# Handing the row maxima over per half batch, with the exponentials six steps behind, four fills off the Vector engine, own memory for the normed tile, and the context load issued by the Scalar engine

## The chip, the cores and the metric

The kernel runs on one core of a Trainium2 chip. A core has a matrix engine (PE; PEld is its weight load), a Vector engine (DVE), a Scalar engine (ACT), a GpSimd engine (POOL) and a Sync engine (SP) that issues most DMAs here. Every engine works through its own list of instructions in order; they meet through semaphores. The metric is the device time of one execution in microseconds: before the change 610.93 us, the median of three runs (609.81 to 611.48).

## The reference

A cross attention and a feed-forward block with block-quantized operands. Cut to what is computed:

```python
x = x + attention(layernorm(x), ctx, ctx)      # x (8, 256, 512), ctx (8, 256, 128)
x = x + ffn(layernorm(x))
# attention: 32 query heads, 8 key/value heads of 16, the context is both keys and values
scores  = einsum('bkgsd,bktd->bkgst', qh, kh) / 4
weights = softmax(scores, axis=-1)
out     = einsum('bkgst,bktd->bkgsd', weights, vh)
# ffn: every matrix and every activation is rounded in blocks of 32 to a shared exponent
inter = silu(mx(x, w_gate)) * mx(x, w_up)      # w_gate, w_up (2048, 512)
y     = mx(inter, w_down)                      # w_down (512, 2048)
```

The softmax needs the maximum of each row of scores before its exponentials.

## The kernel before

Everything is written out as one software pipeline over *steps* s, here from -9 to 90. A step handles one key/value head of one batch (8 batches of 8 heads, so heads g = 0 to 63) in every stage at once, each stage so many steps behind: the constants `LAG_...` say how many. At step s the *maximum stage* handles head s, the *exponential stage* head s - 10 (`LAG_EXP`), the values one step later, the feed-forward block a quarter of a row tile (512 columns) at 23 steps behind (`LAG_FFN`), its down projection two steps further. The layer norm of x and its transposition into query terms run ahead: the statistics 14 steps before a batch's first head (`LAG_STATS`), the three transposition groups ("q" uses, 12 steps before), the store of the terms to a scratch in HBM (`LAG_STORE`), the loads of them into the score operands `qT` and `kT` (the first half of the heads 3 steps before the batch, `LAG_LOW`, 12 DMAs on SP; the second half 2 steps after its start, `LAG_HIGH`, 6 DMAs). The weights are quantized in 24 chunks, one in each of the first 24 steps (`W_STEPS`), on DVE, POOL, ACT and PE.

The order of the instructions on each engine is the order in which the loops are written; no scheduler changes it. In a step the four quarters of a maximum (`row_max`, L630) and of the exponentials (`exps`, L493) alternate with what else is due.

The scores are computed twice, once for the maximum (L803) and once transposed for the exponential (L821). The second product carries the negated maxima in three extra rows of its contraction: these rows are the *handover*. Once per batch, after all 8 heads have their maxima in `nm`, POOL splits them into three bf16 terms (L441 to L447, `LAG_NEG` = 8 steps after the batch's start), PE transposes them ("m" use, L844, `LAG_M` = 9), ACT copies them out of PSUM (L520) and issues three DMAs that write them into rows 96 to 98 of `qT` (L523). PE waits for these DMAs before the batch's first exponential product (L814), in step 10 of the batch.

One PSUM bank, `abank`, is shared in a fixed order by the q uses, the handover, the values and the transposition of attention outputs ("o" uses, in steps 16 and 19 of a batch).

Three more places matter. DVE's list begins with four fills: `va` with zeros (L601) and three key rows with ones (L603). The context of a batch, 128 KB, is loaded by SP (L338) into `qc`, and ACT waits for it (L590) when it fills the values `va`. The normed tile `y` of the feed-forward block shares memory with the scratch of the weights' quantization, so DVE waits for the last weight (L719) before the first of these tiles.

Of the kernel before, what the change touches and what calls it, by code (L numbers as in the profile page):

```python
# [37 lines left out]
G = H // KV  # L38
I = 2048
# [30 lines left out]
DELAYS = (5, 3)  # L70
# [7 lines left out]
def build(nc, x, ctx, w_gate, w_up, w_down, out):  # L78
    stack = ExitStack()
    with stack:  # L80
# [29 lines left out]
        nres = sb("nres", [P, NC, H], F32)  # L110
        ns = sb("ns", [P, NC, 3, H], BF16)
        mT = sb("mT", [3 * H, S], BF16)
# [7 lines left out]
        ffn = sb("ffn", [P, 5120], F32)  # L120
# [9 lines left out]
        y = part(0, E, F32)  # L130
        th = part(512, IB, F32)
        gth = part(1536, IB, F32)
        u = [part(first, IB, F32) for first in (2048, 4608)]
        y8, y8c, u8, u8c = (part(2560 + 128 * i, 128, F8) for i in range(4))
        yq, uq = (part(3072 + 256 * i, 256, BF16) for i in range(2))
        hT = part(3584, 512, BF16).rearrange("p (t c i) -> p t c i", t=2, c=EC)
# [147 lines left out]
        def extra_uses(s):  # L284

            for group in range(3):
                b = early(s, LAG_QT + group)
                if b is not None:
                    return [("q", 3 * b + group), None]
            b = batch(s, LAG_M)  # L290
            if b is not None:
                return [("m", b), None]
# [36 lines left out]
        def _(sp):  # L329
            sp.dma_start(xr[:, 0], x[0].rearrange("(c p) e -> p c e", p=P)).then_inc(x_loaded[0], 16)  # L330
            for s in range(FIRST, LAST):
                b = early(s, LAG_STATS)
                if b is not None:
# [4 lines left out]
                    sp.dma_start(qc[:, :, E:QW], ctx[b].rearrange("(c p) e -> p c e", p=P)).then_inc(ctx_loaded, 16)  # L338
# [6 lines left out]
                b = early(s, LAG_STORE)  # L345
                if b is not None:
# [3 lines left out]
                b = 0 if s == LAG_STORE + DELAYS[0] else batch(s, LAG_LOW) or None  # L350
# [126 lines left out]
        def _(act):  # L477
# [37 lines left out]
            def extra(use):  # L515

                if use and use[0] == "m":
# [4 lines left out]
                    for t in range(3):  # L522
                        act.dma_start(qT[use[1] % 2][KROWS + t:KROWS + t + 1, :, :], mT[t * H:t * H + H, :]).then_inc(m_loaded, 16)  # L523
# [436 lines left out]
```

## Time and profile before

| | us |
|---|---|
| median of three runs | 610.93 |
| the profiled execution, its own time | 612.38 |
| the span of its trace | 610.6 |

The trace is that of one execution. Busy time in it is 523.3 us on DVE, 469.8 us on PE, 352.4 us on ACT and 322.1 us on POOL. Most views that are used below are the *timeline* (one line for an instruction or a run of equal ones: start, duration, engine, line, what it writes and reads, and in brackets how long the engine was idle before it and what ended that) and *windows* (busy time of every engine in a stretch). A line that begins with SPq or ACTq is the issue of a DMA. The number of a step can be found in the trace by its four maxima (L630): the first four are step 0.

### The profile page before, as it was taken

To read this page: it belongs to the slowest core of one execution; us is meant where nothing else is said; L and a number is where in the kernel's file an instruction comes from. 1 tells how busy PE (TensorE), PEld (TensorE's weight loads), DVE (VectorE), ACT (ScalarE), POOL (GpSimd) and SP (SyncE) were. 2 spreads that over 40 slices of the span, in tenths; PEclk is the share of its full clock that TensorE was granted. 3 is DMA by queue.
4 is the path that set the end of the run, shared out by engine and by line. 5 is a ranking of instruction groups with operands and counts; after the bars stand their busy time and mean duration, and the time that the engine had idled before them with its cause. 6 is when DMAs were issued, how large, how long until landed. Compare 5 with 4: busy or idle time off the path is not lost.

```text
span 610.6 us, 10415 instructions
## 1 busy us (share of the span) xinstructions
PE 469.8 (77%) x3293; PEld 238.8 (39%) x3344; DVE 523.3 (86%) x1020; ACT 352.4 (58%) x641; POOL 322.1 (53%) x364
## 2 busy tenths in 40 slices
PE   0414556467777789998999999899999989987785
PEld 0212333223333345454544545454444544442231
DVE  8995999999857589989989997999999887787763
ACT  1653444258757747765865686566565677643221
POOL 3784665565523055436545653654555466566643
PEclk9999999998889989999999999999999999998877
DMA  5397698821915925295263509226250000000000
GB/s 193 125 189 168 151 168 186 199 75 35 144 32 67 94 60 89 30 132 74 42 77 91 75 14 148 50 24 64 39 67 18 2 23 18 2 19 18 17 18 18
DMA packets 61878, 46.68 MB, mean 76 GB/s; under 512 B 3712, under 2 KB 52608, under 8 KB 61824
## 3 DMA queue, kind: packets, MB, share of 16 engines
q1 hardware_dynamic: 55168, 33.04, 35.2%
q10 hardware_dynamic: 6656, 12.98, 7.1%
q8 instruction: 27, 0.44, 0.4%
q14 instruction: 27, 0.22, 0.2%
HBM read 33.55 MB, written 12.06 MB: 75 GB/s over the span
## 4 chain that ended last, share of the span: by engine, by line
PE 39%; DVE 21%; issue 13%; POOL 9%; ACT 8%; DMA 4%; ACTq 2%; SPq 2%; POOLq 0%; DVEq 0%; another core or an unknown queue 0%
PE abank L871 7%; DVE nm L630 6%; PE wabs L927 6%; PE scores L803 5%; PE scores L821 5%; PE gate_ps L885 5%; PE up_ps L894 5%; DVE wmax L606 3%; DVE ffn L684 3%; POOL ffn L411 2%; ACTq L523 2%; ACT pt L493 2%; ACT qTs L504 2%; DVE ffn L676 2%; POOL ffn L452 2%
## 5 line engine op out<-in xcount | busy, mean ns | idle before, releaser
L630 DVE TENSOR_REDUCE nm<-scores 128x2 f32<-128x512 f32 x256 | 172.5, 681 | 32.7 <-PE scores L803 31.7
L493 ACT ACTIVATE pt<-scores 128x512 f32<-128x512 f32 x256 | 150.5, 595 | 40.2 <-PE scores L821 35.6
L411 POOL TENSOR_TENSOR ffn<-ffn,u_inv 128x512 fp8e4<-128x512 f32 x64 | 67.2, 1049 | 137.0 <-DVE u_inv L616 137.0
L803 PE MATMUL scores<-kT,qT 96*128 96x256 bf16 x512 | 109.7, 304 | 31.9 <-ACT pt L493 24.7
L821 PE MATMUL scores<-qT,kT 99*128 99x512 bf16 x256 | 101.7, 397 | 3.6 <-DVE nm L630 2.2
L803 PEld LDWEIGHTS scores<-kT,qT 96*128 96x128 bf16 x512 | 50.5, 107 | 79.3 <-ACT pt L493 40.0
L452 POOL TENSOR_TENSOR ffn<-ffn,u_exp 128x512 bf16<-128x512 fp8e4 x64 | 67.0, 1048 | 26.7 <-DVE ffn L741 24.3
L420 POOL TENSOR_TENSOR ffn<-ffn,wscale 128x1024 bf16<-128x1024 bf16 x24 | 45.7, 1902 | 58.0 <-DVE ffn L690 58.0
L927 PE MATMUL wabs<-wT,ffn 128*128 128x512 bf16 x239 | 65.9, 391 | 11.5 <-ACT ffn L552 8.0
L871 PE MATMUL abank<-pt,va 128*32 128x256 f32 x1024 | 71.5, 398 | 1.5 <-ACT qTs L504 1.0
L894 PE MATMUL up_ps<-wT,ffn 128*128 128x512 bf16 x243 | 65.2, 388 | 4.5 <-DVE ffn L750 3.8
L885 PE MATMUL gate_ps<-wT,ffn 128*128 128x512 bf16 x239 | 65.1, 392 | 1.7 <-DVE ffn L736 0.8
L543 ACT ACTIVATE ffn<-gate_ps 128x512 f32<-128x512 f32 x64 | 38.2, 597 | 48.9 <-PE gate_ps L885 48.8
L552 ACT ACTIVATE ffn<-wabs 128x512 bf16<-128x512 bf16 x64 | 38.2, 597 | 36.8 <-PE wabs L902 36.8
L534 ACT ACTIVATE wabs<-ffn 128x1024 f32<-128x1024 f32 x24 | 24.7, 1027 | 50.0 <-DVE ffn L684 32.9
L741 DVE TENSOR_SCALAR ffn<-ffn 128x512 fp8e4<-128x512 fp8e4 x64 | 39.6, 619 | 12.1 <-POOL ffn L411 12.1
L736 DVE SCALAR_TENSOR_TENSOR ffn<-ffn,gate_ps 128x512 f32<-128x512 f32 x64 | 43.4, 678 | 4.0 <-ACT ffn L543 3.9
L504 ACT ACTIVATE qTs<-abank 128x512 bf16<-128x512 f32 (+1 forms) x72 | 37.7, 524 | 14.1 <-PE abank L860 11.3
L513 ACT ACTIVATE oT<-abank 128x256 f32<-128x256 f32 x64 | 24.7, 386 | 32.7 <-PE abank L871 32.7
L606 DVE TENSOR_REDUCE u_max<-ffn 128x16 f32<-128x512 f32 x64 | 43.2, 675 | 0.3
L750 DVE TENSOR_TENSOR ffn<-ffn,up_ps 128x512 f32<-128x512 f32 x64 | 43.3, 676 | 0.1
L871 PEld LDWEIGHTS abank<-pt,va 128*32 128x32 f32 x1024 | 27.7, 112 | 30.2 <-issue 15.7
(80 smaller groups left out, 730.0 us busy)
## 6 DMA issues: line engine op xcount, KB each, us to landing
qT<-q_scratch SPq DMA_DIRECT2D x96, 128.0 KB, 5.6
q_scratch<-qTs SPq DMA_DIRECT2D x8, 960.0 KB, 9.0
xr<-in_x SPq DMA_DIRECT2D x8, 512.0 KB, 8.1
out<-xr SPq DMA_DIRECT2D x16, 256.0 KB, 2.1
xr<-in_L_ffn_w_gate ACTq DMA_DIRECT2D x6, 512.0 KB, 4.4
kT<-q_scratch SPq DMA_DIRECT2D x48, 64.0 KB, 6.3
xr<-in_L_ffn_w_up ACTq DMA_DIRECT2D x5, 512.0 KB, 6.7
xr<-in_L_ffn_w_down ACTq DMA_DIRECT2D x5, 512.0 KB, 5.6
```

Of the source, the lines that this page charges most:

```text
L411: gp.tensor_tensor(blocks(u8), blocks(u[v % 2]), spread(u_inv[:, :]), ALU.mult, saturate=False).then_inc(u8_done, 1)
L452: gp.tensor_tensor(blocks(uq), blocks(u8c), spread(u_exp[v % 2][:, :]), ALU.mult).then_inc(uq_done, 1)
L493: sc.activation(pt[g % 2][:, tc, hp * 512:hp * 512 + 512], s_bank["exp", 4 * g + n][:, :], ACT.Exp, scale=float(D) ** -0.5).then_inc(exp_d ...
L504: sc.activation(qTs[:, term, first:last, :].rearrange("p q s -> p (q s)"), abank[:, 0:(last - first) * S], ACT.Copy).then_inc((q_one, q_tw ...
L606: return ve.tensor_reduce(out_, in_.rearrange("p (n o) -> p n o", o=BLK), AX.X, ALU.max, apply_absolute_value=True)
L630: ve.tensor_reduce(nm[:, b % 2, c, h:h + 2], scores, AX.X, ALU.max, negate=True).then_inc(max_done, 1)
L803: last = te.matmul(s_bank["max", 4 * g + n][:, j * S:j * S + S], qT[b % 2][0:KROWS, G * kv + 2 * hp + j, c * P:c * P + P], kT[b % 3][0:KRO ...
L821: te.matmul(s_bank["exp", 4 * g + n][:, :], kT[b % 3][0:MROWS, kv, tc * P:tc * P + P], qT[b % 2][0:MROWS, h:h + 2, :].rearrange("p h s -> ...
L871: last = te.matmul(abank[32 * j:32 * j + 32, 0:S], va[:, g // KV % 4, tc, g % KV, :], pt[g % 2][:, tc, j * S:j * S + S], start=(tc == 0), ...
L885: last = te.matmul(gate_ps[:, :], hT[:, t % 2, c, :], wT[:, 0, c * I + col:c * I + col + IB], start=(c == 0), stop=(c == EC - 1))
L894: last = te.matmul(up_ps[:, :], hT[:, t % 2, c, :], wT[:, 1, c * I + col:c * I + col + IB], start=(c == 0), stop=(c == EC - 1))
L927: last = te.matmul(down_ps, uT[:, v % 2, j, :], wT[:, 2, c * E:c * E + E], start=(c == 0), stop=(c == IC - 1))
```

## The change

- The handover goes by half batches: 4 key/value heads, 16 query heads (`HH`). The exponentials follow the maxima by 6 steps, not 10, and all later stages with them (`LAG_FFN` from 23 to 19). The copy on POOL, the transposition and the copy on ACT work on half as many columns or rows, twice as often: `LAG_NEG` 4, `LAG_M` 5, `LAG_EXP` 6 steps after the half's start.
- The first batch's statistics come one step later after the start (`DELAYS` 4 instead of 5 and `FIRST` = -10), so there is one step more ahead of step 0. The steps end at 86, not 90.
- The q groups of batches 2 to 7 stand two steps apart (4, 6 and 0 of 8 steps), the o uses in 3 and 7 of 8.
- The fill of `va` goes to POOL, the fill of the key rows to ACT (as activations with scale 0 and bias 1).
- SP issues the context load of batch 0 only; those of the others are issued by ACT behind the last q group of the batch before.
- `y`, its quantized forms and the transposed tile get memory of their own (1024 more words for each partition), and the waits for the weights move from DVE's first tile to PE.

```diff
-LAG_STORE = -9
-LAG_NEG = 8
-LAG_M = 9
-LAG_EXP = 10
+LAG_NEG = 4
+LAG_M = 5
+LAG_EXP = 6
 LAG_PV = LAG_EXP + 1
-LAG_OT = (LAG_EXP + 6, LAG_EXP + 9)
+LAG_OT = (LAG_EXP + 5, LAG_EXP + 9)
-DELAYS = (5, 3)
+DELAYS = (4, 3)
...
-        ffn = sb("ffn", [P, 5120], F32)
+        ffn = sb("ffn", [P, 6144], F32)
...
-        y = part(0, E, F32)
+        y = part(4608, E, F32)
...
+        def half_batch(s, lag):
+            k = s - lag
+            return k // 4 if 0 <= k < STEPS and k % 4 == 0 else None
+        def q_group(s):
+            for b in range(B):
+                for group in range(3):
+                    if b < len(DELAYS) and s == LAG_QT + KV * b + DELAYS[b] + group:
+                        return 3 * b + group
+                    if b >= len(DELAYS) and s == LAG_QT + KV * b + 2 * group:
+                        return 3 * b + group
+            return None
...
-                b = early(s, LAG_STATS)
-                if b is not None:
-                    if b >= 1:
-                        sp.wait_ge(q_transposed, 3 * b)
-                        sp.wait_ge(va_set, NC * b)
-                    sp.dma_start(qc[:, :, E:QW], ctx[b]...)
...
+            gp.memset(va[:, :, :, :, :], 0.0).then_inc(va_zero, 1)
...
-                b = batch(s, LAG_NEG)
+                b = half_batch(s, LAG_NEG)
                 if b is not None:
-                    pool.wait_ge(max_done, 4 * KV * (b + 1))
+                    negmax = nm[:, b // 2 % 2, :, b % 2 * HH:b % 2 * HH + HH]
+                    pool.wait_ge(max_done, 4 * 4 * (b + 1))
...
+                if term == 2 and last == QW // P and b + 1 < B:
+                    act.wait_ge(q_transposed, 3 * (b + 1))
+                    act.wait_ge(va_set, NC * (b + 1))
+                    act.dma_start(qc[:, :, E:QW], ctx[b + 1]...)
...
-                    sc.activation(mT[:, :], abank_bf[0:3 * H, 0:S], ACT.Copy)
+                    sc.activation(mT[:, :], abank_bf[0:3 * HH, 0:S], ACT.Copy)
...
-                        act.dma_start(qT[use[1] % 2][KROWS + t:KROWS + t + 1, :, :], mT[t * H:t * H + H, :])
+                        act.dma_start(qT[b % 2][KROWS + t:KROWS + t + 1, h:h + HH, :], mT[t * HH:t * HH + HH, :])
...
+            for i in range(3):
+                sc.activation(kT[i][KROWS:MROWS, :, :].rearrange("p h s -> p (h s)"),
+                              ident[KROWS:MROWS, 0:1].broadcast_to([MROWS - KROWS, KV * S]),
+                              ACT.Copy, scale=0.0, bias=1.0).then_inc(k_ones, 1)
...
-            ve.memset(va[:, :, :, :, :], 0.0).then_inc(va_zero, 1)
-            for i in range(3):
-                ve.memset(kT[i][KROWS:MROWS, :, :], 1.0).then_inc(k_ones, 1)
...
-                    if t == 0:
-                        dve.wait_ge(w_placed, NCHUNK)
...
-                if n == 0 and kv == 0:
+                if n == 0 and g == 0:
                     pe.wait_ge(k_ones, 3)
-                    pe.wait_ge(m_loaded, 48 * (b + 1))
+                if n == 0 and kv % 4 == 0:
+                    pe.wait_ge(m_loaded, 48 * (g // 4 + 1))
...
+                    if vf == 0:
+                        pe.wait_ge(w_placed, NCHUNK)
```

**The context load on SP.** Sync engine, the last of the twelve score loads of batch 0 (qT, kT) and what follows them: the context (qc), x, and the store of batch 1's terms. Before:

```order
15 L363 DMA qT<-q_scratch 16x16x256
16 L364 DMA kT<-q_scratch 16x8x256
17 L338 DMA qc<-in_ctx 128x2x128
18 L344 DMA xr<-in_x 128x2x512
19 L338 DMA qc<-in_ctx 128x2x128
20 L348 DMA q_scratch<-qTs 128x15x256
```

The same place of the Sync engine now, with the score loads of the second half behind the store:

```order
15 L372 DMA qT<-q_scratch 16x16x256
16 L373 DMA kT<-q_scratch 16x8x256
17 L352 DMA xr<-in_x 128x2x512
18 L357 DMA q_scratch<-qTs 128x15x256
19 L383 DMA qT<-q_scratch 16x16x256 x6
```

Both context loads have left the Sync engine's list; the context of batch 1 no longer stands behind twelve loads.

**The context load on the Scalar engine.** Scalar engine, the third q group of batch 0 (qTs) and the weight chunks around it (wT is the placed weight, wabs its magnitude), before:

```order
16 L483 DMA xr<-in_L_ffn_w_gate 128x2x512
17 L504 ACTIVATE qTs<-abank 128x256 x3
18 L563 ACTIVATE wT<-up_ps 128x2x4x128
19 L534 ACTIVATE wabs<-ffn 128x1024
20 L483 DMA xr<-in_L_ffn_w_gate 128x2x512
```

The same place of the Scalar engine now:

```order
17 L494 DMA xr<-in_L_ffn_w_gate 128x2x512
18 L515 ACTIVATE qTs<-abank 128x256 x3
19 L520 DMA qc<-in_ctx 128x2x128
20 L584 ACTIVATE wT<-up_ps 128x2x4x128
21 L555 ACTIVATE wabs<-ffn 128x1024
22 L494 DMA xr<-in_L_ffn_w_gate 128x2x512
```

The load is issued where the terms are complete, ahead of their store and of the score loads, which need that store.

**The first exponentials.** Scalar engine, from the last weight chunk ahead of the first handover (mT, then three DMAs into qT) to the first exponentials (pt<-scores). Before:

```order
68 L534 ACTIVATE wabs<-ffn 128x1024
69 L483 DMA wspare<-in_L_ffn_w_down 128x1024
70 L520 ACTIVATE mT<-abank 96x256
71 L523 DMA qT<-mT 1x32x256 x3
72 L563 ACTIVATE wT<-up_ps 128x2x4x128
73 L534 ACTIVATE wabs<-ffn 128x1024
74 L483 DMA xr<-in_L_ffn_w_down 128x1024
75 L493 ACTIVATE pt<-scores 128x512 x3
```

The same stretch of the Scalar engine now:

```order
60 L555 ACTIVATE wabs<-ffn 128x1024
61 L494 DMA wspare<-in_L_ffn_w_down 128x1024
62 L535 ACTIVATE mT<-abank 48x256
63 L539 DMA qT<-mT 1x16x256 x3
64 L584 ACTIVATE wT<-gate_ps 128x2x4x128
65 L555 ACTIVATE wabs<-ffn 128x1024
66 L494 DMA xr<-in_L_ffn_w_down 128x1024
67 L504 ACTIVATE pt<-scores 128x512
68 L515 ACTIVATE qTs<-abank 128x512
69 L504 ACTIVATE pt<-scores 128x512
```

The handover and the first exponentials stand three weight chunks earlier, with the same one step between them, and the first step with exponentials now also holds a q group.

## Rows read from the trace of the kernel before

**Rows 1.** The page: busy time, share of the span and instructions of each engine.

```profile
PE 469.8 (77%) x3293; PEld 238.8 (39%) x3344; DVE 523.3 (86%) x1020; ACT 352.4 (58%) x641; POOL 322.1 (53%) x364
```

**Rows 2.** Windows: length, PE, PEld, DVE, ACT, POOL busy, PEclk, DMA, GB/s.

```profile
0.00:9.54 9.54, 0.00 (x0) 0.00 (x0) 7.06 (x4) 1.28 (x1) 1.72 (x12) 1.00 0.83 285
9.54:58.03 48.49, 14.44 (x81) 9.60 (x83) 39.12 (x68) 23.53 (x34) 33.38 (x24) 1.00 0.64 146
58.03:125.78 67.75, 37.15 (x189) 21.35 (x188) 67.04 (x114) 29.32 (x41) 40.19 (x28) 1.00 0.82 168
125.78:161.66 35.88, 26.70 (x180) 11.84 (x180) 34.47 (x59) 27.19 (x47) 20.32 (x14) 0.95 0.42 70
161.66:207.17 45.51, 35.14 (x276) 16.07 (x279) 30.21 (x55) 31.72 (x61) 12.26 (x19) 0.93 0.55 76
207.17:483.42 276.25, 252.46 (x1929) 133.25 (x1963) 254.32 (x528) 179.84 (x349) 140.86 (x182) 0.99 0.44 63
483.42:537.54 54.12, 51.35 (x388) 24.69 (x393) 41.06 (x90) 39.27 (x76) 32.36 (x42) 1.00 0.05 17
537.54:610.60 73.06, 52.50 (x257) 22.01 (x260) 50.01 (x106) 20.27 (x34) 41.02 (x44) 0.86 0.04 15
```

**Rows 3.** Timeline of DVE and ACT at the start; landing times of the first weight loads.

```profile
1.22 1.76 DVE L601 MEMSET va<- 128x2048 f32 x1 [1.22 <-PEq L950]
...
9.54 1.22 DVE L606 TENSOR_REDUCE wmax<-xr 128x32 f32<-128x1024 f32 x1
...
13.32 1.03 ACT L534 ACTIVATE wabs<-ffn 128x1024 f32<-128x1024 f32 x1 [9.74 <-POOL ffn L427]
...
DMA to landing us min/median/max: 5.3/7.7/8.8
```

**Rows 4.** Timeline around the context load of batch 1: SP, ACT, DVE.

```profile
43.52 0.39 SPq L338 DMA_DIRECT2D qc<-in_ctx  x1
...
52.68 0.31 ACT L595 ACTIVATE va<-qc 128x128 f32<-128x128 f32 x1 [6.98 <-DMA qc<-in_ctx]
...
54.14 1.23 DVE L676 SCALAR_TENSOR_TENSOR ffn<-wabs,ffn 128x1024 f32<-128x1024 f32 x1 [5.52 <-ACT wabs L534]
...
58.03 0.69 DVE L630 TENSOR_REDUCE nm<-scores 128x2 f32<-128x512 f32 x1 [1.41 <-PE scores L803]
```

**Rows 5.** Timeline of PE at batch 3's first maximum; then the waits of SP.

```profile
214.37 0.39 PE L803 MATMUL scores<-kT,qT 96*128 96x256 bf16 x2 [2.87 <-DMA kT<-q_scratch]
...
SPq L357 <- PE scores L821: 149.5, 6, 42.6
```

**Rows 6.** Timeline of batch 3's handover: POOL, ACT, PE.

```profile
275.81 0.24 POOL L441 CAST ns<-nm 128x64 bf16<-128x64 f32 x1
276.82 0.31 POOL L447 TENSOR_TENSOR ns<-nres,ns 128x64 bf16<-128x64 f32 x1
...
279.04 0.37 ACT L520 ACTIVATE mT<-abank 96x256 bf16<-96x256 bf16 x1
279.44 1.81 ACTq L523 DMA_DIRECT2D qT<-mT  x3
281.30 0.60 ACT L493 ACTIVATE pt<-scores 128x512 f32<-128x512 f32 x1 [1.89 <-PE scores L821]
...
284.59 0.38 PE L821 MATMUL scores<-qT,kT 99*128 99x512 bf16 x1
```

**Rows 7.** Timeline of POOL and DVE just after; then all of L741.

```profile
282.14 1.05 POOL L416 TENSOR_TENSOR ffn<-ffn,y_inv 128x512 fp8e4<-128x512 f32 x1
...
282.21 1.25 DVE L741 TENSOR_SCALAR ffn<-ffn 128x512 fp8e4<-128x512 fp8e4 x1
...
L741 DVE TENSOR_SCALAR ffn<-ffn x64: 417/427/1255, 219.7 to 602.6; 128x512 fp8e4<-128x512 fp8e4 x64
```

**Rows 8.** Lines of the o uses on DVE (ns min/median/max).

```profile
L639 DVE RECIPROCAL rden<-abank x32: 242/256/259, 170.1 to 548.2; 128x16 f32<-128x16 f32 x32
...
L643 DVE TENSOR_TENSOR att<-abank,rden x32: 423/424/425, 170.4 to 548.5; 128x256 f32<-128x256 f32 x32
```

More of the change, by code:

```diff
@@ L128, in part @@
             return v if dt == F32 else v.bitcast(dt)
-        y = part(0, E, F32)
+        y = part(4608, E, F32)
         th = part(512, IB, F32)
         gth = part(1536, IB, F32)
[L133 to L136, printed above, removed]
+        u = [part(first, IB, F32) for first in (2048, 0)]
+        u8, u8c, y8, y8c = (part(first, 128, F8) for first in (2816, 2944, 5120, 5248))
+        uq, yq = (part(first, 256, BF16) for first in (3328, 5376))
+        hT = part(5632, 512, BF16).rearrange("p (t c i) -> p t c i", t=2, c=EC)
         uT = part(4096, 512, BF16).rearrange("p (t c i) -> p t c i", t=2, c=IB // P)
@@ L284, in extra_uses @@
         def extra_uses(s):
-            for group in range(3):
-                b = early(s, LAG_QT + group)
-                if b is not None:
[L289 to L292, printed above, removed]
+            i = q_group(s)
+            if i is not None:
+                return [("q", i), None]
+            i = half_batch(s, LAG_M)
+            if i is not None:
+                return [("m", i), None]
             for half in range(2):
@@ L344, in _ @@
                     sp.dma_start(xr[:, b + 1], x[b + 1].rearrange("(c p) e -> p c e", p=P)).then_inc(x_loaded[b + 1], 16)
-                b = early(s, LAG_STORE)
-                if b is not None:
+                i = q_group(s - 1)
+                if i is not None and i % 3 == 2:
+                    b = i // 3
                     sp.wait_ge(abank_read, a_read["q", 3 * b + 2])
@@ L349, in _ @@
                                  qTs[:, :, :, :].rearrange("r t c s -> r (t c) s")).then_inc(q_stored, 16)
-                b = 0 if s == LAG_STORE + DELAYS[0] else batch(s, LAG_LOW) or None
+                b = 0 if q_group(s - 1) == 2 else batch(s, LAG_LOW) or None
                 if b is not None:
@@ L519, in extra @@
                     act.wait_ge(m_loaded, 48 * use[1])
-                    sc.activation(mT[:, :], abank_bf[0:3 * H, 0:S], ACT.Copy).then_inc(abank_read, 1)
+                    sc.activation(mT[:, :], abank_bf[0:3 * HH, 0:S], ACT.Copy).then_inc(abank_read, 1)
                     act.wait_ge(abank_read, a_read[use])
+                    b, h = use[1] // 2, use[1] % 2 * HH
                     for t in range(3):
-                        act.dma_start(qT[use[1] % 2][KROWS + t:KROWS + t + 1, :, :], mT[t * H:t * H + H, :]).then_inc(m_loaded, 16)
+                        act.dma_start(qT[b % 2][KROWS + t:KROWS + t + 1, h:h + HH, :], mT[t * HH:t * HH + HH, :]).then_inc(m_loaded, 16)
             for n in range(3):
                 load_weights(n)
+            act.wait_ge(id_one, 1)
+            for i in range(3):
+                sc.activation(kT[i][KROWS:MROWS, :, :].rearrange("p h s -> p (h s)"),
+                              ident[KROWS:MROWS, 0:1].broadcast_to([MROWS - KROWS, KV * S]),
+                              ACT.Copy, scale=0.0, bias=1.0).then_inc(k_ones, 1)
             for s in range(FIRST, LAST):
@@ L624, in row_max @@
                 b, hp, c = g // KV, n // 2, n % 2
-                if n == 0 and g % KV == 0 and b >= 2:
-                    dve.wait_ge(n_res, b - 1)
+                if n == 0 and g % 4 == 0 and b >= 2:
+                    dve.wait_ge(n_res, 2 * (b - 2) + g % KV // 4 + 1)
                 dve.wait_ge(smax_ready, 4 * g + n + 1)
@@ L843, in extra @@
                     for c in range(NC):
-                        last = te.transpose(abank_bf[0:3 * H, c * P:c * P + P], ns[:, c].rearrange("p t h -> p (t h)"), ident[:, :])
+                        last = te.transpose(abank_bf[0:3 * HH, c * P:c * P + P], ns[:, c].rearrange("p t h -> p (t h)"), ident[:, :])
                     last.then_inc(m_transposed, 1)
```

17 lines of the change are left out of this document (10 added, 7 removed).

## The prediction

> **What bounds the kernel now.** I read the busy times first [rows 1]: DVE works 523.3 of 610.6 us (86%), PE 77%. DVE is nearest to a bound, yet 87 us of its time are idle, and the question is where. The pipeline is a row of stages with different limits, so I cut the span at step borders [rows 2]; a border is the first maximum of a step. The reader is to see how full DVE is in each row. The first row is the start, with 9.54 us of fills and waiting. Then come A, weights alone (steps -9 to -1); B, weights and maxima (0 to 9); C, weights, maxima and exponentials (10 to 14); D, maxima and exponentials (15 to 22); E, these and the feed-forward block (23 to 63); F, exponentials and feed-forward (64 to 73); G, the rest. In B DVE is busy 67.04 of 67.75 us, in C 34.47 of 35.88, in E 92%. Those rows can't be squeezed. In D it is busy 30.21 of 45.51 us, in F 41.06 of 54.12, in A 39.12 of 48.49. So the slack lies in the stages where few parts of the pipeline overlap, and in single stalls.
>
> By step: A 4.77 us ((48.49 - 5.52 of a stall named below)/9), B 6.78 (67.75/10), C 7.18 (35.88/5), D 5.69 (45.51/8), E 6.67 ((276.25 - 2.87 of a stall)/41), F 5.41 (54.12/10), G 73.06 as a whole.
>
> **The lag.** The order of work fixes which steps fall into which stage. With the exponentials 6 behind and the feed-forward block 19 behind, and one step more ahead of step 0: A 10 steps, B 6 (0 to 5), C 8 (6 to 13), D 5 (14 to 18), E 45 (19 to 63), F 6 (64 to 69), G unchanged. What the chip does in all is the same, spread over 97 steps instead of 100. At the old paces: A 47.7, B 40.7, C 57.4, D 28.4, E 300.2, F 32.5, G 73.1. I take the paces over because B, C and E are limited by DVE, whose work per step is the same.
>
> C is not quite the same. New in it are one o use, two reciprocals and two products on DVE, which is full there: 2 x (0.256 + 0.424) = 1.36 us [rows 8]. Also two handovers (before, the one of batch 0 lay in B): each holds ACT for a copy of 0.37 and three DMA issues of 1.81 us [rows 6]. ACT has 8.7 us idle in C's 35.88, so these may hide (0) or delay the exponentials behind them on ACT by all of it (4.4). I take half, since ACT is neither full nor free: 2.2. C: 57.4 + 1.4 + 2.2 = 61.0.
>
> In E there are eleven handovers (steps 21 to 61), five before. The six extra cost 0 where DVE has other work, or up to the 1.89 us that ACT's next exponential stood idle behind the issues [rows 6]: 11.3 at most. I take 0: that gap passes while DVE, the full engine of the row, is busy. Halving the columns can only shorten the four POOL operations and the copy; whether three issues of half the rows take less than 1.81 us no row shows. The o uses move off the steps with a layer norm; no DVE work goes away, so 0, between -3 (two such coincidences' worth of o work, 1.36 each, turned into cover) and +3.
>
> **The fills.** DVE's first real work starts at 9.54, right behind the fills [rows 3], while the first weights, issued at 0.73, land after 5.3 us, at about 6.0. The start becomes 6.04: -3.5. The next limit is that load. On ACT the three fills stand ahead of the first weight magnitude; no row shows an activation 2048 wide. From below it costs what DVE's fill of the same size takes, 1.76 us [rows 3], times three; three issues more than these would take it beyond the moment when ACT first has something to do (the first magnitude on ACT, at 13.32 before [rows 3], moves with DVE by 3.5 us, to about 9.8). I take 0, and up to 3 us if an activation is much dearer. The fill of `va` on POOL lies in its idle start (1.72 of 9.54 us busy, [rows 2]).
>
> **The context load.** In A the load of batch 1's context is issued at 43.52, behind the twelve score loads, and lands at about 52.6; ACT stands still 6.98 us, and DVE behind it 5.52 [rows 4]. Now ACT issues it right behind the third q group, before the store that these loads wait for. The stall goes: -5.5, already taken out of A's pace. Late next are the score loads themselves: step 0 needs all twelve. Step 0 would start at 6.0 + 47.7 = 53.8 instead of 58.03, while the chain of terms, store and loads starts 3.5 us earlier. ACT's 0.39 us issue repeats seven times in all and I count it as nothing, at most 3 us.
>
> **The score loads of later batches.** Before, SP held the loads of a batch's first half until the exponentials of two batches earlier had left the buffer (149.5 us of waiting in six waits [rows 5]); once this stalled PE 2.87 us. With the exponentials four steps earlier this wait ends four steps earlier: -2.9, already out of E's pace. The wait that took the context load off SP costs nothing, since SP waited there for others.
>
> **The memory of the normed tile.** The first tile no longer waits for the last weight; that wait moves to PE at step 19, five steps after the last chunk is started. Cost and gain 0.
>
> **The sum.** 6.0 + 47.7 + 40.7 + 61.0 + 28.4 + 300.2 + 32.5 + 73.1 = 589.6 us of span against 610.6, that is -21.0. The profiled execution took 612.38, 1.78 more than its span: 591.4. The median of the runs is 610.93, 1.45 below the profiled one: about **590 us**.
>
> **A rule that speaks against it.** [Rows 7] show a Vector instruction (L741) of 1.25 us, usually 0.427, which began just after a POOL product and ended just after it. The Trainium skill (SBUF — State Buffer, Who interferes with whom) says that the two engines share one pair of ports as an exclusive lock, and that the later of the two blocks for the whole instruction. The trace agrees in this row (1.25 us beside a product of 1.05). As a mechanism of this kernel: a handover's four POOL operations run from 275.81 to 277.13 [rows 6], 1.32 us; eight more handovers could hold DVE up to 10.6 us, which gives 600.5 us. Against it: they are short, and reductions out of PSUM fill most of DVE's time.
>
> **Rivals.**
> - *The loads are the limit at the start.* For: the DMA engines moved 168 GB/s in B and 146 in A [rows 2]. If step 0 still waits for data, the 5.5 us stay: 595.5. The Trainium skill (DMA: Bandwidth & Descriptors, Issuing engines are not separate DMA queues) says that issuing from another engine adds no bandwidth; the 9.1 us that the context took to land behind twelve loads don't contradict it, and by it alone the stall would only change its place.
> - *DVE stays at 86%.* If the idle time in D and F is a fixed share and not a matter of overlap, only the fills leave: (523.3 - 7.0)/0.857 = 602.4 of span, 602.8 us in a run. Against it is that DVE's fill differs so much between rows: 66% in D, 92% in E.
> - *The exponentials wait for the handover: slower.* From POOL's first copy to the product that needs it, 8.8 us pass (275.81 to 284.59, [rows 6]), and a step of E takes 6.67. The place is PE's wait for the three DMAs, at which everything behind it on PE stands. If the copy could begin only with its step, each of 15 handovers would be late by 2.1 us: +31.5, about 621 us. It ends slower from 21/15 = 1.4 us each. Against it: the same distances of one step each held before, so POOL's copy in one step, the transposition in the next and the product in the third still have two steps, 13.3 us.
> - *Handovers partly in the way.* All 11.3 us of E and the other 2.2 of C paid: 603.5.
>
> **Chances.** The forecast, 583 to 597: 0.68. The loads: 0.08. The port lock: 0.04. DVE's fixed share: 0.05. Handovers partly: 0.07. The handover in full: 0.06, of which 0.04 slower and 0.02 no change. Below 583, if the o uses and the later part of the start's stall (the 1.41 us, [rows 4]) give more: 0.02. About 0.3% (1.8 us) is what a measurement of this kernel tells from no change. Faster 0.94, same 0.02, slower 0.04. The range of 8 in 10 is 580 to 601: it takes in the unknown costs of fills (3), issues (3) and loads (5.5) above, and the o uses (3) and what else of the start's stall below; it leaves out the cases beyond 601.
>
> **What would show it.** DVE's first reduction at 6 us and not 9.5; no idle gap of over 2 us on DVE between 40 and 60 us; step 0 at about 54; the first exponential near 95 us and not 127; 45 steps of E of 6.7 us; 16 handovers, with the products behind them not waiting for their DMAs; no wait of PE for a score load. The forecast is wrong if PE's idle time before the exponential product at each half batch is over 1 us, or if E's steps take 7 us and more, which alone would eat 15 us.

## The result: slower by 0.65%, not faster by 3.4%

The changed kernel takes 615.16 us (median of 20 runs, 610.18 to 620.53), the kernel before 610.55 us (20 runs, 607.00 to 615.38). The ratio is 1.0065, 95% interval 1.0040 to 1.0091. The forecast was 590.0, with a range of 580 to 601. The profiled execution of the changed kernel took 612.21 us, 2.1 more than its span of 610.1; it lies on the lower side of its runs, so the trace shows a little less loss than the median.

Below is the page's first part of the changed kernel: busy time, share, instructions. Against [rows 1] DVE has 7.0 us less to do, which is what its fills took, and yet the span is the same.

```profile
PE 472.9 (78%) x3360; PEld 237.1 (39%) x3360; DVE 516.3 (85%) x1016; ACT 360.7 (59%) x652; POOL 329.6 (54%) x397
```

The windows of the changed kernel, cut at the same events as [rows 2]: start, A, B, C, D, E, F, G. The columns are length, PE, PEld, DVE, ACT and POOL busy, granted clock, DMA share, GB/s.

```profile
0.00:6.03 6.03, 0.00 (x0) 0.00 (x0) 0.00 (x0) 3.72 (x3) 3.46 (x13) 1.00 0.68 230
6.03:55.34 49.31, 16.02 (x90) 10.26 (x91) 43.36 (x75) 28.85 (x38) 36.85 (x26) 1.00 0.73 181
55.34:98.72 43.38, 23.13 (x117) 13.09 (x116) 40.84 (x70) 20.16 (x28) 25.24 (x21) 1.00 0.88 162
98.72:163.74 65.02, 44.39 (x303) 20.43 (x302) 55.82 (x97) 40.08 (x69) 34.78 (x30) 0.82 0.54 102
163.74:196.40 32.66, 25.07 (x188) 11.09 (x187) 20.74 (x40) 21.57 (x40) 9.26 (x13) 0.90 0.64 95
196.40:506.85 310.45, 282.72 (x2179) 146.14 (x2176) 281.99 (x581) 202.37 (x397) 160.67 (x226) 1.00 0.42 58
506.85:539.07 32.22, 30.71 (x235) 14.39 (x234) 23.39 (x53) 23.59 (x46) 18.89 (x27) 1.00 0.05 19
539.07:610.08 71.01, 50.87 (x261) 21.69 (x259) 50.17 (x105) 20.32 (x34) 40.42 (x44) 0.88 0.04 15
```

Set against the forecast's terms: start 6.03 (6.0 foreseen), A 49.3 (47.7), B 43.4 (40.7), C 65.0 (61.0), D 32.7 (28.4), E 310.5 (300.2), F 32.2 (32.5), G 71.0 (73.1). The steps fell into the stages as counted; the paces of B, C, D and E did not hold. Look at DVE's idle time in C: 65.02 - 55.82 = 9.2 us over 8 steps, where [rows 2] had 35.88 - 34.47 = 1.4 over 5. In E it is 28.5 of 310.5, before 21.9 of 276.3 (2.9 of it the stall of [rows 5]). The stages called full had room to become longer.

Two places show how. The first is the handover of half batch 1, in a timeline (start, length, engine, line, operation; in brackets the idle time before it and what ended it).

```profile
115.67 0.38 SPq L357 DMA_DIRECT2D q_scratch<-qTs  x1
116.09 5.11 SPq L383 DMA_DIRECT2D qT<-q_scratch  x6
...
120.63 1.81 ACTq L539 DMA_DIRECT2D qT<-mT  x3
...
121.24 0.68 SPq L352 DMA_DIRECT2D xr<-in_x  x1
...
130.29 0.61 PE L838 MATMUL scores<-qT,kT 99*128 99x512 bf16 x1 [2.86 <-DMA qT<-mT]
...
131.36 0.69 DVE L648 TENSOR_REDUCE nm<-scores 128x2 f32<-128x512 f32 x1 [2.92 <-PE scores L819]
```

The three small transfers (8 KB each) are issued behind the store of batch 2's terms (960 KB) and the six loads of batch 1's second half (128 KB each), and a load of x (512 KB) goes out among them. The product that needs them starts only at 130.29, 7.9 us after the issues end (120.63 + 1.81); PE stands 2.86 us and DVE 2.92 us. Each transfer's time from issue to landing was 2.1 to 3.0 us before; now the line reads as follows (nanoseconds of the issue, then microseconds to landing).

```profile
L539 ACTq DMA_DIRECT2D qT<-mT x48: 510/608/1076, 91.7 to 516.1; - x48
...
  PE scores L838: 6.3, 6
...
DMA to landing us min/median/max: 1.8/2.4/8.4
```

The second place is any handover of E. Here is half batch 6's on ACT, PE and DVE; PE's wait is the same 1.35 to 1.37 us in ten of E's eleven, and 1.83 in one.

```profile
265.93 0.36 ACT L535 ACTIVATE mT<-abank 48x256 bf16<-48x256 bf16 x1
266.33 1.80 ACTq L539 DMA_DIRECT2D qT<-mT  x3
...
267.09 0.38 PE L838 MATMUL scores<-qT,kT 99*128 99x512 bf16 x1
268.17 0.60 ACT L504 ACTIVATE pt<-scores 128x512 f32<-128x512 f32 x1 [1.88 <-PE scores L838]
...
268.83 0.39 PE L819 MATMUL scores<-kT,qT 96*128 96x256 bf16 x2 [1.35 <-ACT pt L504]
...
272.10 0.69 DVE L648 TENSOR_REDUCE nm<-scores 128x2 f32<-128x512 f32 x1 [0.61 <-PE scores L819]
```

While ACT issues, no exponential runs. The banks of scores are not emptied, so PE can't start the next maxima's scores (1.35 us), and a little later DVE runs dry (0.61 us). Bracketed names need care: the 1.88 is put down to PE, whose product was done at 267.47; what held ACT from 266.33 on was its own three issues.

The idle time of the groups in the changed kernel (line, engine, operation, count; busy us, mean ns; idle us before them and what ended it):

```profile
L504 ACT ACTIVATE pt<-scores 128x512 f32<-128x512 f32 x256 | 151.2, 595 | 61.6 <-PE scores L838 52.5 <-issue 8.0
...
L819 PE MATMUL scores<-kT,qT 96*128 96x256 bf16 x512 | 106.9, 295 | 36.8 <-ACT pt L504 34.3 <-DVE nm L648 2.1
...
L648 DVE TENSOR_REDUCE nm<-scores 128x2 f32<-128x512 f32 x256 | 173.6, 683 | 42.6 <-PE scores L819 40.8
...
L757 DVE TENSOR_SCALAR ffn<-ffn 128x512 fp8e4<-128x512 fp8e4 x64 | 39.6, 619 | 9.6 <-POOL ffn L421 9.6
```

The third row is used as a meter between kernels that differ only in the handover: DVE's idle time before a maximum, 42.6 us here.

### The profile page after: what moved, and what is told of

Same layout as the page of the kernel before. It is cut to its first block, busy times and chain, and to the rows that moved or that the text cites. A ratio compares the mean times of both kernels' runs of the same rounds, so it can differ in the third digit from the quotient of the medians.

```text
span 610.1 us, 10600 instructions
## 1 busy us (share of the span) xinstructions
PE 472.9 (78%) x3360; PEld 237.1 (39%) x3360; DVE 516.3 (85%) x1016; ACT 360.7 (59%) x652; POOL 329.6 (54%) x397
## 4 chain that ended last, share of the span: by engine, by line
PE 42%; POOL 16%; issue 15%; DVE 10%; ACT 6%; DMA 6%; ACTq 4%; POOLq 0%; DVEq 0%
PE abank L888 8%; PE gate_ps L904 6%; PE wabs L948 6%; PE scores L838 6%; PE scores L819 6%; DMA qT<-mT 5%; PE up_ps L913 5%; POOL ffn L437 5%; POOL ffn L430 4%; ACTq L539 3%; DVE nm L648 2%; ACT pt L504 2%; POOL ffn L463 2%; PE abank L867 2%; POOL ffn L421 2%
## 5 line engine op out<-in xcount | busy, mean ns | idle before, releaser
L648 DVE TENSOR_REDUCE nm<-scores 128x2 f32<-128x512 f32 x256 | 173.6, 683 | 42.6 <-PE scores L819 40.8
L819 PE MATMUL scores<-kT,qT 96*128 96x256 bf16 x512 | 106.9, 295 | 36.8 <-ACT pt L504 34.3
L819 PEld LDWEIGHTS scores<-kT,qT 96*128 96x128 bf16 x512 | 48.3, 104 | 86.0 <-ACT pt L504 52.8
L888 PE MATMUL abank<-pt,va 128*32 128x256 f32 x1024 | 74.0, 410 | 3.2 <-DVE att L661 2.1
L948 PE MATMUL wabs<-wT,ffn 128*128 128x512 bf16 x256 | 67.6, 386 | 10.0 <-ACT ffn L573 8.8
L913 PE MATMUL up_ps<-wT,ffn 128*128 128x512 bf16 x256 | 67.3, 385 | 3.8 <-DVE ffn L766 3.8
L904 PE MATMUL gate_ps<-wT,ffn 128*128 128x512 bf16 x256 | 67.1, 384 | 0.6 <-DVE ffn L752 0.6
L757 DVE TENSOR_SCALAR ffn<-ffn 128x512 fp8e4<-128x512 fp8e4 x64 | 39.6, 619 | 9.6 <-POOL ffn L421 9.6
L752 DVE SCALAR_TENSOR_TENSOR ffn<-ffn,gate_ps 128x512 f32<-128x512 f32 x64 | 43.4, 679 | 3.8 <-ACT ffn L564 3.3
L555 ACT ACTIVATE wabs<-ffn 128x1024 f32<-128x1024 f32 x24 | 24.7, 1028 | 36.0 <-DVE ffn L702 21.9
L838 PEld LDWEIGHTS scores<-qT,kT 99*128 99x128 bf16 x256 | 25.2, 98 | 42.5 <-issue 16.7
```

The costliest lines, as they stand in the source:

```text
L648: ve.tensor_reduce(nm[:, b % 2, c, h:h + 2], scores, AX.X, ALU.max, negate=True).then_inc(max_done, 1)
L752: ve.scalar_tensor_tensor(gth, th, 1.0, gate_ps[:, :], ALU.add, ALU.mult).then_inc(gth_done, 1)
L819: last = te.matmul(s_bank["max", 4 * g + n][:, j * S:j * S + S], qT[b % 2][0:KROWS, G * kv + 2 * hp + j, c * P:c * P + P], kT[b % 3][0:KRO ...
L838: te.matmul(s_bank["exp", 4 * g + n][:, :], kT[b % 3][0:MROWS, kv, tc * P:tc * P + P], qT[b % 2][0:MROWS, h:h + 2, :].rearrange("p h s -> ...
L888: last = te.matmul(abank[32 * j:32 * j + 32, 0:S], va[:, g // KV % 4, tc, g % KV, :], pt[g % 2][:, tc, j * S:j * S + S], start=(tc == 0), ...
L904: last = te.matmul(gate_ps[:, :], hT[:, t % 2, c, :], wT[:, 0, c * I + col:c * I + col + IB], start=(c == 0), stop=(c == EC - 1))
```

## The experiments

The theory after the result: the handover costs time in two ways, its data land late behind bulk loads (B, C, D), and the issues themselves hold ACT (everywhere). The rivals: POOL's operations hold DVE; the lag of 6 is itself too short; other parts of the change cost what the lag gives. Every kernel was timed in turn with the kernel before on its chip, and the ratio is to that.

**Without the collision.** The changed kernel; SP holds the bulk transfers back until the handovers under way have landed.

```diff
+                    if b >= 2:
+                        sp.wait_ge(m_loaded, 48 * (2 * b - 2))
                     sp.wait_ge(abank_read, a_read["q", 3 * b + 2])
                     sp.dma_start(q_scratch[b]...
...
                     sp.wait_ge(q_stored, 16 * (b + 1))
+                    if b == 1:
+                        sp.wait_ge(m_loaded, 48)
```

> The Sync engine's bulk transfers (the store of a batch's terms and what follows it) wait until the handover of their step has landed; for batch 1 the score loads wait too. Landing theory (the handover's three small DMAs land late behind the bulk loads, and PE stands before the exponential product 2.1 + 2.9 + 1.5 + 0.6 + 0.3 + 0.3 + 0.7 = 8.4 us in all in the changed kernel's trace, and loses TensorE clock by it): these waits go, 600 to 606 us. Issue theory (the three DMA issues on the Scalar engine, 1.81 us at each of 16 handovers, hold the exponentials up): at most the 8 us, and the steps with the feed-forward block stay at 6.9 us; if the landing were not the point at all, 613 to 616 us.

Measured: 607.46 us, ratio 0.9925 (0.9888 to 0.9962). Its idle times:

```profile
L842 PE MATMUL scores<-qT,kT 99*128 99x512 bf16 x256 | 102.8, 402 | 0.8 <-DVE nm L652 0.4 <-DMA qT<-mT 0.2
...
L652 DVE TENSOR_REDUCE nm<-scores 128x2 f32<-128x512 f32 x256 | 173.8, 683 | 37.2 <-PE scores L823 35.2
```

PE's wait for the handover's data falls from 6.3 to 0.2 us, and the kernel gains 1.4% (1.0065 to 0.9925, about 8 us), a little less than the landing theory asked for. E stays at 310.6 us: the collision is not E's loss.

**Issued by SP.** The changed kernel; the same three transfers, but SP issues them at the head of the handover's step.

```diff
-                        act.dma_start(qT[b % 2][KROWS + t:KROWS + t + 1, h:h + HH, :], mT[t * HH:t * HH + HH, :]).then_inc(m_loaded, 16)
...
+                i = half_batch(s, LAG_M)
+                if i is not None:
+                    sp.wait_ge(abank_read, a_read["m", i])
+                    b, h = i // 2, i % 2 * HH
+                    for t in range(3):
+                        sp.dma_start(qT[b % 2][KROWS + t:KROWS + t + 1, h:h + HH, :], mT[t * HH:t * HH + HH, :]).then_inc(m_loaded, 16)
```

> The Sync engine issues the three handover DMAs, ahead of its bulk transfers of that step, and the Scalar engine only copies. Issue theory: the Scalar engine's gap of 1.89 us at each handover goes, with it PE's of about 1.35 us; the 45 steps with the feed-forward block return to about 6.7 us from 6.9; together with the bulk loads now standing behind the handover 590 to 598 us. Landing theory alone: the waits of 8.4 us go, the steps stay at 6.9 us, 602 to 606 us. If neither is the point: 613 to 616 us.

Measured: 587.64 us, ratio 0.9600 (0.9570 to 0.9631), below even the 590 to 598 us of the issue theory. It beats both kernels. Two things change at once here: ACT issues nothing, and SP puts the handover ahead of its own bulk transfers, so that it lands after 1.8 to 3.0 us (8.4 at worst before). A handover of E in it, and C, D and E in its windows:

```profile
387.53 0.36 ACT L541 ACTIVATE mT<-abank 48x256 bf16<-48x256 bf16 x1
387.79 0.58 ACT L510 ACTIVATE pt<-scores 128x512 f32<-128x512 f32 x1
387.92 1.77 SPq L352 DMA_DIRECT2D qT<-mT  x3
```

```profile
97.62:156.79 59.17, 45.02 (x305) 21.74 (x303) 55.65 (x97) 41.05 (x70) 34.78 (x30) 0.83 0.63 117
156.79:184.29 27.50, 22.87 (x183) 10.12 (x182) 20.73 (x39) 21.06 (x40) 9.26 (x13) 0.94 0.63 86
184.29:482.53 298.24, 283.54 (x2182) 145.96 (x2181) 279.87 (x581) 203.06 (x397) 160.70 (x226) 1.00 0.47 65
```

```profile
L650 DVE TENSOR_REDUCE nm<-scores 128x2 f32<-128x512 f32 x256 | 172.3, 682 | 19.4 <-PE scores L821 19.2
```

The exponential now starts 0.26 us after the copy does, not 2.24. C, D and E take 59.2, 27.5 and 298.2 us, where 61.0, 28.4 and 300.2 were forecast for the changed kernel. DVE's idle time before a maximum falls by 23.2 us (42.6 to 19.4), nearly all of the 24.8 us that the span loses. The granted clock of C (0.83 here, 0.82 there) and E (1.00 in both) is the same, so the clock doesn't carry the difference.

**Both together.** Issued by SP, with the loads held back as above.

> The changed kernel with the handover issued by SP (587.64 us) and the bulk loads of scores and projections held back until the handovers that are under way have landed, as in the run that cut the landing waits. Theory: what is left of waiting for the handover's data at the exponential product (4.8 us in seven waits in the kernel with SP issuing) goes, 583 to 587 us. Rival: those waits are covered by DVE, which is full there, or the loads held back come late themselves: 587 to 590.

Measured: 589.23 us, ratio 0.9643 (0.9600 to 0.9685); the interval overlaps that of SP alone. The time is the rival's, but its reason is not shown: the waits for the handover's data (weight loads included) only fell from 4.8 us in seven to 3.5 in five, and PE's wait for score loads rose from 1.0 to 2.4 us. What the run does give is the price of issuing alone. Against the first experiment, with the bulk transfers held back in both, moving the issues from ACT to SP is worth 18.2 us (607.46 to 589.23), 1.14 for each of 16 handovers; the other 7.7 us (615.16 to 607.46) are the late landing.

**Halves, but a lag of 10.** The changed kernel with one number changed.

```diff
-LAG_EXP = 6
+LAG_EXP = 10
```

> Everything of the change, half batches included, but the exponentials 10 steps behind as before, so a handover has five steps to land. Landing theory: no wait before the exponential products, and a pace of the full steps as in the kernel before (6.7 us): about 603 us (610.6 less 3.5 and 4 of the start). Issue theory: the full steps with twice the handovers stay near 6.9 us, about 611 to 614 us although nothing waits for a landing.

Measured: 615.43 us, ratio 1.0081 (1.0050 to 1.0112).

```profile
L504 ACT ACTIVATE pt<-scores 128x512 f32<-128x512 f32 x256 | 151.2, 596 | 56.3 <-PE scores L838 49.1 <-issue 5.9
...
L838 PE MATMUL scores<-qT,kT 99*128 99x512 bf16 x256 | 102.5, 400 | 1.3 <-DVE nm L648 1.0
```

No product waits for the handover's data any more, and the kernel is still slower than the one before, just above the 611 to 614 us of the issue theory. Two things use up what the other parts bring (8.8 us, below). One is the start: this kernel keeps the change's extra step ahead of step 0. (The change moves step 0 one step later behind the first batch's statistics, which stand in the first step of the list before and after.) Step 0 starts at 56.1 us here, and at 49.9 to 51.0 us in the four kernels of whole batches below, which have the fills, the context load and the memory of the change but not this step. The other is E: batch 5 (steps 40 to 47) takes 55.87 us, against 55.84 with the lag of 6 in the first experiment and 53.87 with SP issuing. So the short lag has no part in E's pace. Against the first experiment, where no data is late either, the lag of 6 is worth 8 us (615.43 to 607.46).

**Twice the issues.** The first experiment's kernel, where nothing lands late, with each transfer cut in two: six issues of ACT per handover, the same bytes.

```diff
                     for t in range(3):
-                        act.dma_start(qT[b % 2][KROWS + t:KROWS + t + 1, h:h + HH, :], mT[t * HH:t * HH + HH, :]).then_inc(m_loaded, 16)
+                        for j in range(2):
+                            act.dma_start(qT[b % 2][KROWS + t:KROWS + t + 1, h + 8 * j:h + 8 * j + 8, :],
+                                          mT[t * HH + 8 * j:t * HH + 8 * j + 8, :]).then_inc(m_loaded, 16)
```

> e1 (loads wait for the handover) with each handover DMA cut in two by heads: the same bytes, six issues on the Scalar engine instead of three. Issue theory: each handover holds the exponentials about 1.8 us longer, at 1.1 to 1.8 us of it on the path 625 to 636 us, and the full steps grow from 6.90 to 7.2 us or more. Landing theory: the same bytes land after about the same time, 606 to 610 us.

Measured: 664.27 us, ratio 1.0881 (1.0838 to 1.0923). By the medians that is 56.8 us over the kernel with three issues, 3.55 us for each of 16 handovers and not the 1.8 expected. One handover of it, and the clock just after:

```profile
375.33 3.92 ACTq L544 DMA_DIRECT2D qT<-mT  x6
...
379.30 0.60 ACT L508 ACTIVATE pt<-scores 128x512 f32<-128x512 f32 x1 [4.00 <-issue]
...
379.95 0.61 PE L825 MATMUL scores<-kT,qT 96*128 96x256 bf16 x2 [3.47 <-ACT pt L508]
...
380.60 0.69 DVE L654 TENSOR_REDUCE nm<-scores 128x2 f32<-128x512 f32 x1 [1.90 <-PE scores L825]
...
383.34 0.69 DVE L654 TENSOR_REDUCE nm<-scores 128x2 f32<-128x512 f32 x1 [1.12 <-PE scores L825]
```

```profile
379.90:383.10 3.20, 3.15 (x21) 1.13 (x22) 1.62 (x3) 1.46 (x4) 0.80 (x1) 0.50 0.55 159
383.40:386.20 2.80, 2.80 (x17) 1.43 (x16) 2.12 (x5) 1.48 (x4) 0.00 (x0) 1.00 1.03 290
```

```profile
L763 DVE TENSOR_SCALAR ffn<-ffn 128x512 fp8e4<-128x512 fp8e4 x64 | 39.6, 618 | 8.1 <-POOL ffn L425 8.1
```

PE's wait grows from 1.35 to 3.47 us, by 2.12, for 2.12 us of more issuing (1.80 to 3.92): one for one. The rest comes behind it. TensorE, which had stood still for 3.47 us, runs at its lower level (1.2 GHz) for about 3 us: a granted clock of 0.50 in the first window and of 1.00 again in the second, and a pair of products takes 0.61 instead of 0.38 us. DVE stands another 1.12 us there. So the longer stall cost more than itself. In E of the changed kernel the clock stayed at 1.00. POOL has no share in this that the trace shows: the Vector instruction of [rows 7] (last fence) takes 39.6 us as before.

**Everything but halves and lag.** The kernel before with the fills moved, the context issued by ACT and the normed tile's own memory; whole batches, lag 10.

> The kernel before with the fills off the Vector engine, the context issued by the Scalar engine and the normed tile's own memory, but the handover per whole batch and the lag of 10. If these parts bring what the prediction summed for them (3.5 us of fills, 5.5 us of stall): 601 to 603 us. If the start is limited by the loads: 605 to 607 us. If they cost something later: 610 us or more, and then the lag is not what made the changed kernel slow.

Measured: 602.37 us, ratio 0.9848 (0.9816 to 0.9880), 8.8 us faster than the kernel before on its chip. And the fills alone:

```diff
-            ve.memset(va[:, :, :, :, :], 0.0).then_inc(va_zero, 1)
-            for i in range(3):
-                ve.memset(kT[i][KROWS:MROWS, :, :], 1.0).then_inc(k_ones, 1)
```

> The kernel before with the four fills off the Vector engine and nothing else. The prediction's term: 3.5 us less, 607 to 608 us, with the first reduction at about 6 us. If the stall behind the context load grows by as much, because that load is limited by the DMAs and not by the Vector engine: 610 to 612 us.

Measured: 606.67 us, ratio 0.9939 (0.9909 to 0.9970), -3.9 us. Both sizes agree with the forecast's terms (9.0 and 3.5 us); these parts don't eat the gain.

**Whole batches, issued by SP.** The kernel of all other parts (602.37 us above), with SP issuing its eight handovers.

> e4 (the other parts, handover per whole batch, lag 10) with the three handover DMAs issued by the Sync engine. Issue theory: the eight handovers of the kernel before held the Scalar engine too; by e1 against e2 (20 us for 16 handovers, 1.2 us each) 8 of them give 8 to 10 us: 592 to 595 us, with full steps of 6.6 us and not 6.73. Then what half batches and the lag of 6 bring by themselves is only e2's 587.6 less that, about 5 to 7 us. If the issue hurts only with the shorter lag: 600 to 603 us.

Measured: 600.23 us, ratio 0.9841 (0.9810 to 0.9872), the same as with ACT issuing (0.9848). The 592 to 595 us of the issue theory were missed: eight handovers on ACT cost next to nothing here, though PE waits as long at each. [Rows 6] show ACT's idle 1.89 us before the exponential; the first fence is PE's wait just behind it, in the kernel before. The second has windows of the kernel before, the step ahead of the handover and the handover's own (from maximum to maximum), and the third the same two steps of the changed kernel.

```profile
281.95 0.39 PE L803 MATMUL scores<-kT,qT 96*128 96x256 bf16 x2 [1.59 <-ACT pt L493]
```

```profile
270.42:278.76 8.34, 7.68 (x59) 4.31 (x59) 8.20 (x19) 5.03 (x10) 5.05 (x10) 1.00 0.06 16
278.76:285.52 6.76, 5.12 (x42) 2.53 (x42) 6.69 (x14) 3.57 (x8) 4.29 (x6) 1.00 0.31 91
```

```profile
286.39:293.53 7.14, 6.63 (x50) 3.29 (x49) 6.86 (x17) 5.48 (x12) 4.98 (x10) 1.00 0.33 97
293.53:301.08 7.55, 5.91 (x45) 2.62 (x44) 6.77 (x13) 3.48 (x8) 4.15 (x4) 1.00 1.02 176
```

In the handover's step DVE is busy 6.69 and 6.77 us, in 6.76 and in 7.55. Before, its work filled the step. The step ahead was the longest of its batch, 8.34 us with an o use and a layer norm together, DVE full and PE waiting for it; so PE's later wait met a DVE with work in hand. In the change the o use is moved off this step, the step takes 7.14 us, and behind it DVE runs dry. That reading was tested next.

**The o use moved, ACT and SP issuing.** To test that: the two kernels of whole batches again, with one number changed so that the o use lies where the change has it.

```diff
-LAG_OT = (LAG_EXP + 6, LAG_EXP + 9)
+LAG_OT = (LAG_EXP + 5, LAG_EXP + 9)
```

> The kernel before with the change's other parts (602.37 us in its own run), and the first o use moved from the step of the first exponential's sixth follower to the fifth, where the changed kernel has it (the step of a batch with a layer norm no longer holds the o use); whole batches, lag 10, handover issued by ACT in the step behind. Theory: in the kernel before, the handover cost nothing because the step ahead of it was long (8.34 us, DVE busy with the o use and a layer norm) and PE had exponential products ready while ACT issued. Then here the step ahead shrinks to about 7.1 us, the handover's step grows from 6.75 to 7.1 or more, and the eight handovers show: 604 to 607 us, 4 to 7 us above the same kernel with SP issuing. Rival: the place of the o use has nothing to do with it, the cost comes from halves and their number; then the handover's step stays 6.75 and the two kernels of this pair stand 2 us apart, as the pair with the old place did (602.37 and 600.23).

> The same with the handover's three DMAs issued by SP. Theory: step 0 of 8 is 7.1, step 1 is 6.75, a batch in the stage of all parts takes 52.0 to 52.2 us as with the old place: 599 to 601 us. Rival: the same, and the kernel with ACT issuing is at 601 to 603.

Measured, on one chip: 604.08 us with ACT issuing (0.9888, 0.9848 to 0.9929), 596.88 with SP issuing (0.9765, 0.9722 to 0.9809). DVE's idle time before a maximum, ACT issuing and then SP issuing:

```profile
L631 DVE TENSOR_REDUCE nm<-scores 128x2 f32<-128x512 f32 x256 | 173.2, 683 | 31.7 <-PE scores L802 29.8
```

```profile
L633 DVE TENSOR_REDUCE nm<-scores 128x2 f32<-128x512 f32 x256 | 172.7, 683 | 26.9 <-PE scores L804 25.7
```

With the o use moved, the same eight handovers cost 7.2 us on ACT, 0.9 each, where they had cost 2.1 us in all by the medians and 0.4 by the ratios. The lengths of the steps show where. This table has batch 5 (steps 40 to 47), in us from the first maximum of a step to that of the next; the handover of a whole batch is in step 1 of the eight, those of half batches in steps 5 and 1.

| kernel | 0 | 1 | 2 | 3 | 4 | 5 | 6 | 7 | batch |
|---|---|---|---|---|---|---|---|---|---|
| whole, o use in old place, ACT | 8.35 | 6.76 | 6.40 | 6.09 | 6.99 | 7.32 | 7.02 | 5.75 | 54.68 |
| whole, old place, SP | 8.33 | 6.75 | 6.39 | 6.09 | 6.91 | 7.32 | 7.02 | 5.74 | 54.55 |
| whole, o use moved, ACT | 7.31 | 6.98 | 6.62 | 6.10 | 7.06 | 7.32 | 7.02 | 6.75 | 55.16 |
| whole, moved, SP | 7.30 | 6.76 | 6.40 | 6.09 | 6.91 | 7.32 | 7.02 | 6.75 | 54.55 |
| halves, loads held back, ACT | 7.14 | 7.11 | 6.62 | 6.10 | 7.13 | 7.45 | 7.54 | 6.75 | 55.84 |
| halves, loads held back, SP | 7.13 | 6.76 | 6.39 | 6.09 | 7.12 | 6.76 | 6.87 | 6.75 | 53.87 |

In the old place steps 1 and 2 are the same whichever engine issues; with the o use moved they are 0.44 us longer on ACT (6.98 in the handover's step, where 7.1 or more was expected). So the place of the o use was the cover of the handover in step 1. It isn't all of the story for halves: there the handover in step 1 costs 0.58 us (steps 1 and 2), and the new one in step 5, which has no o use in the step ahead of it, before or after the change, 1.36 (steps 5 and 6). With SP issuing, the move of the o use leaves the batch at 54.55; the lower median (0.9765 against 0.9841, intervals that just meet, and below the 599 to 601 of the theory) is not explained by it.

## Why the prediction was wrong

*What bounds the kernel: right as far as it went.* DVE was read as the full engine of B, C and E. That was true of the kernel before, and its pace could be taken over where nothing holds the exponentials up: issued by SP, E runs at 298.2/45 = 6.63 us a step, forecast 6.67. But the same row can become longer, which the forecast's paces left out.

*The lag: right.* The steps moved between the stages as counted. With SP issuing, halves and a lag of 6 take the kernel of whole batches from 600.23 (o use in its old place) or 596.88 (in its new one) to 587.64: 12.6 or 9.2 us. The forecast had 12.0 for lag, o uses and score loads together, less what it charged for handovers (21.0 - 3.5 - 5.5); without that charge of 2.2 it is 14.2.

*The handovers: the step that failed.* The forecast said "The six extra in E cost 0 where DVE has other work", and took half of two in C: 2.2 us in all. The mechanism was seen ([rows 6] show 1.81 us of issues and the 1.89 us behind them) but priced at the lower end, because "that gap passes while DVE, the full engine of the row, is busy". The runs show 18.2 us for the issues in its place (607.46 to 589.23, nothing late in either), 1.14 for each of 16. The ground was true of one handover in one schedule: in step 1, behind a step with an o use. The change moves the o uses, which I counted at 0, and so takes the cover from the old handovers; and the new ones, in step 5, never had that cover. By the table, the six new ones of E cost 1.36 us each, 8.2 of the 11.3 us that I had named as the most; the old ones, which I didn't count at all, 0.58 each. The forecast named the cover and didn't ask which handovers stand behind it after the change.

*The landing.* No term allowed the handover's data to take longer than the 2.1 to 3.0 us of before. The handovers come earlier and more often and meet the bulk transfers: 8.4 us at worst, 7.7 us of time (615.16 to 607.46). Both together close the account: 590.0 less the 2.2 charged, plus 18.2 and 7.7, is 613.7 us, and 615.16 was measured. The sign that I had set, over 1 us of PE idle before the exponential product at each half batch, looked at the wrong wait: PE stood over 1 us there at 3 of 16 (2.07, 2.86 and 1.54 us), while the loss of E stood before the next maximum's scores (1.35 us).

*Rivals.* "The exponentials wait for the handover: slower" named the right outcome, on a price of 2.1 us each from POOL's copy to the product; PE's wait for the data is 6.3 us in six places, and 2.07 before the first product, for which the profile names no other engine. "Handovers partly in the way" had the right mechanism and too small a size, since it counted eight handovers only and ended at 603.5. The port lock adds nothing that the traces show: DVE's busy time is that of before less the fills (516.3 us), and the Vector instruction of [rows 7] has 39.6 us in 64, with 15 of 64 long ones, in the changed kernel; in the kernel before it reads the same, and with six issues too. The reason that I gave against it was wrong in one figure: the reductions out of PSUM are 172.5 of DVE's 523.3 us, a third and not most.

```profile
L741 DVE TENSOR_SCALAR ffn<-ffn 128x512 fp8e4<-128x512 fp8e4 x64 | 39.6, 619 | 12.1 <-POOL ffn L411 12.1
```

Eight more handovers on POOL didn't make one more of these long. DVE as a fixed 86% gave 602.4 of span; SP issuing has 585.3 with the same 1016 instructions on DVE.

*The small terms.* Fills: first reduction at 6.03, as predicted; -3.9 us alone against -3.5. The context stall is gone, but one of 2.08 us came in its place, just over the bound that I had set:

```profile
49.73 1.22 DVE L624 TENSOR_REDUCE wmax<-xr 128x32 f32<-128x1024 f32 x1 [2.08 <-DMA xr<-in_L_ffn_w_up]
...
55.34 0.69 DVE L648 TENSOR_REDUCE nm<-scores 128x2 f32<-128x512 f32 x1 [1.15 <-PE scores L819]
```

Step 0 starts at 55.34, forecast about 54. That is the rival of the loads in a small form, 1.6 us of A. The score-load stall of [rows 5] is gone: no load ends a wait of the maximum's products (L819).

*The rule on issuing engines.* The Trainium skill (DMA: Bandwidth & Descriptors, Issuing engines are not separate DMA queues) says that issuing from several engines saves only the sequencer's time, usually small beside the transfer. No run here measures bandwidth by issuing engine; with the bulk transfers held back a transfer lands after a median of 1.9 us from ACT and 1.8 from SP. The time of issuing is not small here: 0.6 us on ACT for each transfer, beside 1.8 to 2.4 us to its landing. The measurement decides: to take it off ACT's stream is worth 2.8% (0.9925 to 0.9643, held back in both).

*What stays open.* Why a handover in step 5 costs more than twice one in step 1 was not tested, nor was the changed kernel with an o use ahead of each handover and ACT issuing. By the table, whole batches with the o use moved lose 0.61 us each on ACT, 4.9 us for eight; the rest of the 7.2 is not placed. How much of the changed kernel's spread (610 to 620 us in 20 runs; 584.6 to 588.5 in 6 with SP issuing) comes from the clock in B to D was not separated: B ran at 1.00 in its trace and at 0.62 in that of the first experiment. Kernels measured on different chips are best compared by their ratios to the kernel before; by ratios the issues cost 17.2 us and the landing 8.5.

## What to carry to other kernels

An issue of a transfer is work of the engine that issues it: count it on that engine's stream like an instruction, and give it to an engine that has nothing urgent behind it. When a cost in the trace of before is hidden, find the cover in the schedule and ask whether the change moves that cover; if it does, price the cost in full for every occurrence; and look whether the new occurrences stand behind a cover at all. An engine at 92% in a stage is bound by itself only as long as those that feed it stay ahead, so read how far ahead they are.

## What the runs showed of the hardware

An issue costs ACT about as much for 16 rows as for 32 (median 608 and 609 ns) and for 8 rows 627 ns: cutting a transfer in two doubles the cost of issuing it. A transfer of 8 KB that lands after 1.8 us at best took up to 8.4 us behind a store of 960 KB and six loads of 128 KB, and beside a load of 512 KB, all issued by another engine. Behind a stall of 3.47 us TensorE's granted clock fell to its lower level (0.50) for about 3 us, in a stage that ran at 1.00 with three issues and at 0.93 on average with six. So twice the issues cost about four times as much: 1.14 us a handover with three, 4.7 (1.14 + 3.55) with six.
